# ScalarE copies the maxima and the logits ahead of its exponential in slot 5, and three items get extra products on TensorE

### What is the reference?

```python
def _attn(q_in, k_in, v_in, wq, bq, wk, bk, wv, bv, wo, bo, causal):
    Q = (q_in @ wq + bq).reshape(Bq, Sq, H, HD)
    Kp = (k_in @ wk + bk).reshape(Bq, Sk, H, HD)
    V = (v_in @ wv + bv).reshape(Bq, Sk, H, HD)
    scores = jnp.einsum('bqhd,bkhd->bhqk', Q, Kp) / jnp.sqrt(jnp.float32(HD))
    if causal:
        scores = jnp.where(mask, scores, -jnp.inf)
    a = jax.nn.softmax(scores, axis=-1)
    o = jnp.einsum('bhqk,bkhd->bqhd', a, V).reshape(Bq, Sq, Dm)
    return o @ wo + bo
...
x = _layernorm(x + _attn(x, x, x, ..., True), ln1_g, ln1_b)
x = _layernorm(x + _attn(x, encoder_output, encoder_output, ..., False), ln2_g, ln2_b)
x = _layernorm(x + _moe(x, router_w, router_b, e_w1, e_b1, e_w2, e_b2), ln3_g, ln3_b)
```

### Which lines change?

ScalarE's slot 5 gets a new order: copy of the negated maxima of item c+1, copy of the router logits, exponential of item c, and then the DMA that puts the maxima into `q_stack`; before, it was exponential, copy of the maxima, DMA, copy of the logits. In slot 0 the order stays. TensorE gets five products of 128x128 by 128x256 in each of slots 1 to 5 of the cycles 29, 30 and 31, after the slot's transposed scores and scores; they go into `misc[0]`, which nobody reads then.

```diff
@@ minus_max(it, half), ScalarE
                 a.activation(m_neg[half][it % 2][:, :], bk[0:H // 2, 0:S], ACT.Copy, scale=-1.0).then_inc(act_m, 1)
+
+            def place_maxima(it, half):
+
                 eng.wait_ge(act_m, 2 * it + half + 1)
 
                 a.dma_start(q_stack[it % NSTK][ROWS:P:TILE, 4 * half:4 * half + 4, :].bitcast(F32),
@@ the slots, ScalarE
                 for p in range(SLOTS):
+                    if p == 5:
+
+                        if there(smax):
+                            minus_max(smax, 0)
+                        if there(norm - 1) and is_cross(norm - 1):
+                            it = norm - 1 - B
+                            eng.wait_ge(pe_lg, it + 1)
+                            a.activation(tables.lg[:, it * ST:(it + 1) * ST, :].rearrange("p t e -> p (t e)"),
+                                         misc[2][:, S:S + ST * E], ACT.Copy).then_inc(act_lg, 1)
                     if there(now):
                         exponentials(now, p)
+                    if p == 5 and there(smax):
+                        place_maxima(smax, 0)
@@
                         if there(now):
                             minus_max(now, 1)
+                            place_maxima(now, 1)
@@
-                    if p == 5:
-                        if there(smax):
-                            minus_max(smax, 0)
-                        if there(norm - 1) and is_cross(norm - 1):
-                            it = norm - 1 - B
-                            eng.wait_ge(pe_lg, it + 1)
-                            a.activation(tables.lg[:, it * ST:(it + 1) * ST, :].rearrange("p t e -> p (t e)"),
-                                         misc[2][:, S:S + ST * E], ACT.Copy).then_inc(act_lg, 1)
@@ TensorE
+            def keep_warm(bk, n):
+
+
+                for k in range(n):
+                    pe.matmul(misc[bk][:, 0:S], w_hi["cq"][:, k % DC, 0:P], xt_hi[:, k % DC, :], start=True, stop=True)
+
@@ the slots, TensorE, after weights(now, p) and scores(smax, p)
+                    if there(now) and proj >= ITEMS and 1 <= p <= 5:
+
+                        wait(eng, act_m, 2 * now + 2)
+                        wait(eng, act_v, ITEMS)
+                        keep_warm(0, 5)
```

### What did one profiled run look like?

How to read it: one execution, slowest core, us unless ns; L and a number is a source line. 1 busy time by engine, 2 the same in 40 slices (tenths; PEclk the granted TensorE clock), 3 DMA queues, 4 the chain that set the end, 5 groups by cost and what they waited for, 6 DMA issues and landing times. The chain is left out here.

```text
span 1334.9 us, 32402 instructions
## 1 busy us (share of the span) xinstructions
PE 1158.7 (87%) x11271; PEld 988.3 (74%) x11271; DVE 984.1 (74%) x1749; ACT 845.7 (63%) x1676; POOL 620.2 (46%) x865
## 2 busy tenths in 40 slices
PE   4499999999999999999876139999999999999955
PEld 3377777777766676776544129999999999999833
DVE  2358787888888887878552768888888888888636
ACT  2145555545566565656442129999999999999744
POOL 3004554455545535353326253445555455544348
PEclk9689999999999999989676559999999999999979
DMA  5887888778877887867400337767777677778265
GB/s 123 157 163 167 176 174 172 162 183 186 161 184 182 171 175 171 158 153 135 96 10 16 124 118 260 230 220 233 244 240 227 226 224 236 243 225 228 77 211 182
DMA packets 169988, 234.50 MB, mean 176 GB/s; under 512 B 20256, under 2 KB 130336, under 8 KB 169888
## 3 DMA queue, kind: packets, MB, share of 16 engines
q1 hardware_dynamic: 158112, 203.77, 60.7%
q0 software_dynamic: 10048, 28.85, 6.6%
q10 hardware_dynamic: 1728, 0.53, 0.2%
HBM read 175.98 MB, written 56.39 MB: 174 GB/s over the span
## 5 line engine op out<-in xcount | busy, mean ns | idle before, releaser
L429 ACT ACTIVATE probs<-t_bank 128x768 f32<-128x768 f32 (+1 forms) x256 | 234.9, 918 | 277.2 <-PE t_bank L701 140.1
L1400 DVE TENSOR_TENSOR wl<-w_raw,wh 128x512 fp32r<-128x512 f32 x312 | 215.1, 691 | 24.1 <-ACT wh L1366 2.7
L534 DVE TENSOR_REDUCE maxima<-s_bank 128x4 f32<-128x1024 f32 x128 | 156.1, 1220 | 68.9 <-PE s_bank L674 68.1
L1366 ACT ACTIVATE wh<-w_raw 128x512 fp32r<-128x512 f32 x312 | 198.9, 639 | 6.6 <-PEq L960 6.6
L374 POOL TENSOR_TENSOR ot_lo<-ot,ot_hi 128x256 fp32r<-128x256 f32 x64 | 45.5, 732 | 320.1 <-ACT ot_hi L484 320.1
L1442 PE MATMUL h_bank<-xh,wh 128*128 128x256 f32 x624 | 180.5, 289 | 1.5 <-DVE xl L1404 1.5
L1442 PE MATMUL h_bank<-xl,wh 128*128 128x256 f32 x624 | 177.3, 284 | 0.0
L1442 PE MATMUL h_bank<-xh,wl 128*128 128x256 f32 x624 | 176.8, 283 | 0.0
L1394 DVE TENSOR_TENSOR hl<-h,hh 128x256 fp32r<-128x256 f32 x312 | 132.6, 425 | 60.0 <-ACT h L1356 54.8
L1424 PE MATMUL y_bank<-wh,hl 128*128 128x256 f32 x624 | 176.0, 282 | 0.0
L1424 PE MATMUL y_bank<-wh,hh 128*128 128x256 f32 x624 | 175.6, 281 | 0.2 <-DVE hl L1394 0.2
(11 more groups left out here) (270 smaller groups left out, 2892.3 us busy)
## 6 DMA issues: line engine op xcount, KB each, us to landing
w_raw<-in_L_xattn_e_w_dram SPq DMA_DIRECT2D x78, 1024.0 KB, 5.4
q_stack<-qk_bounce SPq DMA_DIRECT2D x64, 256.0 KB, 4.5
k_stack<-qk_bounce SPq DMA_DIRECT2D x64, 256.0 KB, 6.9
qk_bounce<-q_hi SPq DMA_DIRECT2D x32, 256.0 KB
qk_bounce<-q_lo SPq DMA_DIRECT2D x32, 256.0 KB
qk_bounce<-k_hi SPq DMA_DIRECT2D x32, 256.0 KB
qk_bounce<-k_lo SPq DMA_DIRECT2D x32, 256.0 KB
q_stack<-qk_bounce SPq DMA_DIRECT2D x64, 128.0 KB, 5.0
```

Of the source, the lines that this page charges most:

```text
L429: a.activation(probs[g % 2][:, 2 * (p % 2):2 * (p % 2) + 2].rearrange("p h a s -> p h (a s)")[:, :, 0:cols], t_bank[:, :].rearrange("p (h ...
L534: v.tensor_reduce(maxima[s][:, :, half, :, i].rearrange("p q c -> p c q"), s_bank[:, :].rearrange("p (c q k) -> p c q k", c=2, q=ST), axis ...
L1366: a.activation(piece(wh[near.parity], j), piece(w_raw[near.parity], j), ACT.Copy).then_inc(act_w, 1)
L1400: v.tensor_tensor(piece(wl[near.parity], j), piece(w_raw[near.parity], j), piece(wh[near.parity], j).bitcast(F32), ALU.subtract).then_inc( ...
```

### How fast was the old version?

| | us |
|---|---|
| time, median of 3 runs (1339.75 to 1343.84) | 1343.05 |
| the profiled execution's own time | 1336.82 |
| its span | 1334.9 |
| exponential of slot 0, cycle 29 / 30 / 31 begins at | 645.23 / 670.93 / 694.66 |
| last transpose of attention on TensorE begins at | 734.41 |
| granted clock, 600 to 620 us | 1.00 |
| granted clock, 580 to 600 us | 0.91 |
| granted clock, 660 to 670 us | 0.50 |
| granted clock, 690 to 720 us | 0.67 |
| TensorE busy in 600 to 620 us | 18.63 of 20 |
| VectorE busy in 600 to 620 us | 16.12 of 20 |
| ScalarE busy in 600 to 620 us | 12.45 of 20 |

### What did the forecast say?

The prediction took TensorE to bound both attentions. It summed 12 us (cross-attention), 2 (self-attention), 5 (clock drops) and 5 (last three items) to 24 us off 1343: 1319 us, 8 times in 10 between 1301 and 1333.

### Faster or slower?

Run time went down by 2.6%.

The changed kernel takes 1307.68 us (median of 4 runs, 1304.23 to 1307.92), the kernel before beside it 1342.53 us (4 runs). The ratio is 0.9737, with a 95% interval of 0.9715 to 0.976. The profiled span fell from 1334.9 to 1304.8 us, by 30.1 us.

The account below looks back on a forecast made before the run.

Parts of the forecast that it names:

- What bounds, and the direction: TensorE bounds both attentions; the change makes the kernel faster by over 0.3% with chance 0.89, slower with 0.04.
- Who ends the wait: In cross-attention's slot 5 the output product waits for ScalarE's copy of the maxima, behind the exponential: 1.37 us.
- the cross-attention term: In slot 5 of 13 cross-attention cycles, 0.9 us of the 1.37 us wait is gained each, 12 us.
- The further 0.2 us for the DMA that places the maxima: In cross-attention, TensorE's wait for this DMA, with less room in a shorter cycle, cuts the gain from 1.1 to 0.9 us.
- The clock's drops: In about every second cross cycle the clock halves for some microseconds; without the idle stretch some drops go: 5 us.
- Self-attention, 2 us: In self-attention the slot-5 waits for the maxima are short; the new order gains 2 us there.
- The last three items: At attention's end, extra products win 15 us if the clock holds, else lose 8 to 10, less some 3; counted 5.
- Later phases: The phases after attention start later than it and keep their lengths.

### Why was the prediction right or wrong?

The main cause of the result: from cycle 19 on, when the logits of a finished item have to be copied out as well, TensorE's output product waited in slot 5 of every cycle for ScalarE, 1.37 us and in one cycle 1.96, where it had waited 0.2 to 0.3 us in the cycles without logits; the new order takes this idle time away. In cycles 19 to 28 that gave 19.9 us, 12.8 for the waits and 7.1 for drops of TensorE's clock that followed the idle time. In the last three items the new order alone gave 11.3 us. The new order alone took 1307.1 us, as much as the whole change at 1307.7; the extra products added nothing beside it.

- **What bounds, and the direction: right.** The forecast was 1319 us, faster with 0.89. TensorE is busy for 191.69 of 195.30 us in cycles 19 to 28 now.
- **Who ends the wait: wrong.** I took the releaser that the profile names, the copy of the maxima. The kernel also has a wait for the logits' copy there, which I had overlooked. With the maxima copied first and the logits left behind, the product still started 0.10 us after the logits' copy; with the logits first, the wait fell from 1.37 to 0.55 us and then did end with the maxima. The logits' copy had stood 0.59 us behind the maxima's, because ScalarE waited for its own copy and issued a DMA in between. The forecast didn't suffer, since the change moves both copies.
- **Size of the cross-attention term: right by two errors.** I counted 13 cycles at 0.9 us, 12 us. There are 10 such cycles, as no logits exist before cycle 19, and each gave 1.28 us: 12.8 us. VectorE, for which I had taken off 0.27 us a cycle, took back 2.3 us over the ten, 0.23 us each, so that estimate was good. The further 0.2 us for the DMA that places the maxima was not: it is never waited for in these cycles.
- **The clock's drops: right, a little small.** I counted 5 us; filling the idle time with useless products and leaving the waits as they were gave 7.1 us (cycles 19 to 28 took 208.1 us instead of 215.1, at a granted clock of 1.00 instead of 0.95).
- **Self-attention, 2 us: this step failed.** Its slot-5 waits, 3.8 us over 17 cycles, are gone, yet cycles 0 to 18 took 1.3 us more, which is within what traces of unchanged code differ by (362.0 to 364.8 us): no gain, and a loss is not shown. TensorE's waits for the DMA that places the maxima, at the start of the next cycle, rose from 13.0 to 18.7 us, and between 90 and 430 us alone from 10.2 to 15.2. They were 16.6 to 20.8 us in the three kernels that copy the maxima ahead, and 11.7 to 14.1 in the four that don't. What slot 5 gave was handed back in slot 0. I had counted on an issue up to 0.35 us earlier; in the cycle read it came 1.09 us earlier, and the DMA landed no earlier for it. The granted clock over these cycles, from cycle 2 on, was also 0.98 to 0.99 in the three kernels and 1.00 in the four.
- **The last three items: mechanism half right, size wrong.** I counted 5 us as an average of 15 us won and up to 10 lost. Measured were 11.4 us. I had tied this to the products. Alone they do hold the clock at 1.00 and give 13.1 us; but the new order alone gives 11.3 us. Its waits in slot 5 are gone (1.76, 1.94 and 1.24 us before), and the clock stays at 0.91 through item 29, which falls from 25.70 to 18.71 us. That the one follows from the other is likely, but here, unlike in cycles 19 to 28, it was not tried apart. At the same clock the products cost about 1.5 us in that item, for which 1.8 had been counted. I had treated the two halves as if their gains added up.
- **Later phases: right.** They took 599.3 us before and 600.5 after.

Why the time ended 11 us below the forecast: 2 us of it are the drops, 6 us the last items, and 1 us the cross cycles, less 3 us for self-attention; that makes 6. The rest lies in the spread of the kernel before, whose profiled execution (1336.82 us) ran 6 us under its median of 1342.53. Two later medians of the same kernel were 1339.97 and 1339.4 us.

The Trainium skill, "TensorE: Matmul & The Clock Gate", Part 1 (the HAM clock gate), says that half rate is the default state and that activity releases it. The last items agree: with more work on TensorE, and nothing else changed, the granted clock went from 0.66 (over the 67 us from cycle 29 on) to 1.00 (over 58 us), and they became shorter.

### What carries over to other kernels?

When an instruction waits for several others, compare its start with the end of each of them in the timeline before believing the releaser that the profile names; here the named copy had been done for 0.87 us. Put the short copies on which a busy engine waits ahead of a long one that nobody is in a hurry for, and issue a DMA that needs the engine's own result after the next long instruction, not before it. The DMA's landing is to be watched when the cycle gets shorter: here TensorE's waits for it grew by 5.7 us. A short idle time that comes back every cycle can cost more than its length if the clock falls after it; but the two remedies for the falling clock didn't add up here (13.1 and 11.3 us alone, 11.4 together), so each is to be measured beside the other.

### What did the runs show of the hardware?

- An idle time of 1.36 to 1.37 us, once in each cycle of some 20.8 us in which TensorE was otherwise busy (1.96 us in the last of the ten), went with drops to 1.2 GHz that made six of ten cycles 1.2 us longer. With the gap filled to 0.37 us (0.82 in the last) none of the ten was long (20.7 to 21.1 us).
- The length of one idle time did not decide it alone. Gaps of 1.37 us had a drop behind them in some cycles and none in others. With the logits alone ahead the gap was 0.55 us, 1.14 in cycle 28, and no cycle was long (19.6 to 20.0 us); with the maxima alone ahead it was 0.42 us, 1.01 in cycle 28, and that cycle took 22.4 us, with a clock of 0.50 from 623 to 627 us right behind the gap.
- More work did not always mean a higher clock. In the last items the five products a slot gave a clock of 1.00 with ScalarE's old order and of 0.91 to 0.92 with the new one, in one profiled execution each, though TensorE was idle less in the second. Why was not tried, and stays open.
- A DMA issue in ScalarE's queue took 0.51 to 0.52 us. Behind a wait for ScalarE's own copy it held up the next copy by 0.59 us; behind an exponential of 1.02 us it ran beside it and held up nothing: the logits' copy that came next started 0.10 us before the exponential's end.
